# A perceiver block on one core: the later part of the prologue moved into the first steps of the main block

**Trace summary.** One profiled execution on the slowest core, in us unless ns is written; L12 is line 12 of the kernel. 1 busy time (PEld: TensorE's weight loads), 2 busy tenths in 40 slices (PEclk: granted clock), 3 DMA queues, 4 the chain that ended last, 5 costly groups with the idle time before them and its releaser, 6 DMA issues.

```text
span 810.1 us, 22101 instructions
## 1 busy us (share of the span) xinstructions
PE 715.5 (88%) x7295; PEld 514.8 (64%) x7295; DVE 681.8 (84%) x3005; ACT 597.2 (74%) x2015; POOL 102.8 (13%) x365
## 2 busy tenths in 40 slices
PE   2978775878899999999999999999999977988996
PEld 1546554656666767676777777777777755656652
DVE  5429999998979999999999999999999999723554
ACT  1444787969898888888878788888888786895330
POOL 1000010010111111110212111102020111210100
PEclk9999998989999999999999999999999999999998
DMA  7303410202020202112120202020201010000000
GB/s 266 104 28 118 164 60 2 64 5 71 10 68 14 73 16 67 22 33 56 13 74 11 76 12 75 13 74 13 77 10 20 9 21 9 15 15 3 8 7 17
DMA packets 73897, 36.75 MB, mean 45 GB/s; under 512 B 67305, under 2 KB 69746, under 8 KB 71602
## 3 DMA queue, kind: packets, MB, share of 16 engines
q1 hardware_dynamic: 72336, 34.09, 15.8%
q10 hardware_dynamic: 1442, 1.19, 0.5%
HBM read 25.55 MB, written 4.46 MB: 37 GB/s over the span
## 4 chain that ended last, share of the span: by engine, by line
PE 51%; DVE 29%; ACT 6%; SPq 3%; issue 3%; POOL 0%; DMA 0%; DVEq 0%; ACTq 0%
DVE junk_v L1405 15%; PE expert_ps L913 8%; PE quad_ps L697 7%; PE quad_ps L711 6%; PE quad_ps L755 4%; PE z_ps L807 3%; PE z_ps L828 3%; DVE top L1359 3%; PE quad_ps L913 2%; PE o_ps L768 2%; ACT s_sb L1124 2%; PE quad_ps L734 2%; PE z_ps L856 2%; PE z_ps L789 1%; SPq L499 1%
## 5 line engine op out<-in xcount | busy, mean ns | idle before, releaser
L1405 DVE SCALAR_TENSOR_TENSOR junk_v<-s_sb,tau 128x257 bf16<-128x257 f32 x512 | 221.5, 480 | 1.1
L1124 ACT ACTIVATE s_sb<-s_sb,neg 128x257 f32<-128x257 f32 x256 | 133.6, 536 | 3.9 <-POOL neg L586 3.9
L1116 ACT ACTIVATE junk_a<-s_sb,neg 128x257 bf16<-128x257 f32 x256 | 128.4, 505 | 6.0 <-DVE neg L1439 6.0
L697 PE MATMUL quad_ps<-ctx_sb,wk 128*128 128x257 f32 x448 | 110.5, 390 | 6.8 <-ACT s_sb L1073 6.8
L1359 DVE MAX8 top<-s_sb 128x8 f32<-128x257 f32 x256 | 96.3, 413 | 21.2 <-ACT s_sb L1073 21.2
L1405 DVE SCALAR_TENSOR_TENSOR junk_v<-s_sb,low 128x257 bf16<-128x257 f32 x256 | 109.6, 482 | 0.6
L913 PE MATMUL expert_ps<-f_w_exp,f_xt 128*128 128x512 f32 x192 | 96.8, 627 | 0.3 <-ACT f_xt L1187 0.3
L697 PEld LDWEIGHTS quad_ps<-ctx_sb,wk 128*128 128x128 f32 x448 | 83.5, 197 | 18.8 <-ACT s_sb L1073 6.9
L711 PE MATMUL quad_ps<-wv,ctx_sb 128*128 128x256 f32 x352 | 87.7, 392 | 1.3 <-ACT a_t L1081 1.3
L1081 ACT ACTIVATE a_t<-quad_ps 128x512 f32<-128x512 f32 x128 | 70.0, 604 | 18.4 <-PE quad_ps L755 18.0
L755 PE MATMUL quad_ps<-ident,s_sb 128*128 128x128 f32 x512 | 69.7, 281 | 14.0 <-issue 6.1
(11 more groups left out here) (191 smaller groups left out, 1298.3 us busy)
## 6 DMA issues: line engine op xcount, KB each, us to landing
ctx_sb<-in_ctx_t SPq DMA_DIRECT2D x16, 1028.0 KB, 5.1
x_sb<-in_x SPq DMA_DIRECT2D x4, 512.0 KB, 6.4
queries<-q_t SPq DMA_DIRECT2D x4, 512.0 KB, 3.6
q_bd<-queries SPq DMA_DIRECT2D x128, 16.0 KB, 1.8
f_w_exp<-in_w_exp SPq DMA_DIRECT2D x1, 2048.0 KB
al_wide<-al_t SPq DMA_DIRECT2D x128, 1.0 KB
out_x<-f_acc SPq DMA_DIRECT2D x16, 128.0 KB, 3.4
f_bd<-f_q SPq DMA_DIRECT2D x112, 16.0 KB, 1.9
```

The lines of the kernel that those rows point to most:

```text
L697: mm = nc.tensor.matmul(key_bank(g, m)[:, 0:LK], wk[:, c, m * P:(m + 1) * P], ctx_sb[:, g % 2, b, c, :], start=(c == 0), stop=(c == NC - 1))
L1116: nc.scalar.activation(junk_a[:, r % JUNK, :], s_sb[:, g % 3, r // T, r % T, 0:LK], ACT.Relu, bias=neg4[:, g % 2, r:r + 1], accum_out=f4[: ...
L1124: ins = nc.scalar.activation(row, row, ACT.Relu, bias=neg5[:, g % 2, r:r + 1], accum_out=weight_sum[:, g % 2, r:r + 1])
L1405: newton.post(v.scalar_tensor_tensor(junk_v[:, r % JUNK, :], row, t[:, 0, r:r + 1], row, ALU.is_gt, ALU.mult, accum_out=total[:, 0, r:r + 1]))
```

**Old kernel.**

| what | value |
|---|---|
| time, median of 3 runs | 812.39 us (811.55 to 812.48) |
| the profiled execution's own time | 811.95 us |
| its span | 810.1 us |
| busy share of the span: TensorE (PE), VectorE (DVE), ScalarE (ACT), GpSimd (POOL) | 88%, 84%, 74%, 13% |
| chain that ended last, by engine | PE 51%, DVE 29%, ACT 6% |
| first matmul of the main block / first scores / first threshold pass | 45.48 / 49.37 / 63.91 us |
| median from issue to landing: `ctx_sb`, store of queries, load of spread queries `q_bd` | 5.1, 3.6, 1.8 us |
| granted TensorE clock, mean of the span | 0.979 |

**Computes.**

```python
x = x + xattn(layernorm(x), ctx, ctx)     # 16 heads of 16; Wq, Wk, Wv, Wo with biases; sparsemax
x = x + attn(layernorm(x))                # 16 heads of 16, causal, softmax
x = x + moe(layernorm(x))                 # one expert of 8 for each row, weighted

def xattn(q, k, v):
    qh, kh, vh = heads(q @ Wq + bq), heads(k @ Wk + bk), heads(v @ Wv + bv)
    attn = sparsemax(einsum('bhqd,bhkd->bhqk', qh, kh) * 0.25)
    return merge(einsum('bhqk,bhkd->bhqd', attn, vh)) @ Wo + bo
```

**Change tried.** The prologue keeps only the statistics of all tiles, the normalising, transposing and projecting of the first four tiles (the queries of groups 0 to 3) and their store. The rest moves into the main block. Spreading the queries of groups 0 and 1 is done by the queues of SyncE and ScalarE (half each for group 0). Normalising tiles 4 to 15, the last context row and the bias row come ahead of step -1 on VectorE and TensorE; the transposes of tiles 4 to 15 ahead of and in step -1, `project_last` in step 0, the projections of the later queries in steps 0 and 1. VectorE's addition of the row to all of x, one instruction, stands between the 8th and the 9th maximum of group 0 in step -1. Buffers are borrowed: the normalised tiles lie in the third score buffer, the transposed ones in the experts' weights, which are loaded later. The diff, cut to its core:

```diff
                     sp.dma_start(ctx_sb[:, i], a["ctx_t"][i]).then_inc(ctx_in[i], 16)
-                sp.wait_ge(widened, 1)
-                sp.dma_start(vl_dram, vl_wide[:, :, :]).then_inc(vl_out, 16)
-                for n in range(NG // 4):
-                    sp.wait_ge(q_kept, 2 * n + 2)
-                    sp.dma_start(q_dram[:, G * n:G * n + G].rearrange("p g r q -> p (g r q)"),
-                                 q_t[:, G * n:G * n + G].rearrange("p g c n -> p (g c n)")).then_inc(q_out, 16)
-                    if n == 0:
-                        sp.wait_ge(q_out, 16)
-                        sp.wait_ge(bd_zeroed, 1)
-                        for g in range(2):
-                            spread_first_queries(g)
-                sp.wait_ge(vl_out, 16)
-                sp.wait_ge(q_out, NG // 4 * 16)
+                sp.wait_ge(q_kept, NC)
+                sp.dma_start(q_dram[:, 0:G].rearrange("p g r q -> p (g r q)"), q_t[:, :, :, :].rearrange("p g c n -> p (g c n)")
+                             ).then_inc(q_out, 16)
                 sp.wait_ge(c_in, 32)
...
-                for g in range(NG):
-                    if g % 4 == 0:
-                        dve.wait_ge(x_in[g // 4], 16)
-                    ins = v.bn_stats(stats[:, g, :], x_sb[:, g, :])
-                ins.then_inc(dve_ln, 1)
...
-                dve.wait_ge(normed, NG)
-                v.tensor_tensor(x_sb[:, :, :], x_sb[:, :, :], row[:, :].unsqueeze(1).to_broadcast([P, NG, D]), ALU.add
-                                ).then_inc(row_added, 1)
-                dve.wait_ge(row_added, 2)
...
+                statistics(range(G)).then_inc(dve_ln, 1)
+                roots(0, 0, G)
+                dve.wait_ge(normed, 1)
+                for g in range(G):
+                    v.tensor_scalar(x_n[:, g, :], x_sb[:, g, :], mv[:, g, 0:1], root[:, g:g + 1], ALU.subtract, ALU.mult
+                                    ).then_inc(normed, 1)
+                statistics(range(G, 3 * G))
+                dve.wait_ge(w_in, len(weights) * 16)
+                v.tensor_scalar(bq_s[:, :], bq[:, :], SCALE, None, ALU.mult).then_inc(scaled, 1)
+                for c in range(NC):
+                    v.tensor_copy(bv_b[:, c, :], bv[:, c:c + 1].to_broadcast([P, P]))
+                statistics(range(3 * G, NG)).then_inc(dve_ln, 1)
+                roots(1, G, NG)
+                dve.wait_ge(c_in, 32)
+                v.tensor_reduce(head_mask[:, :], ident[:, :].rearrange("p (h d) -> p h d", d=DH), AX.X, ALU.add).then_inc(normed, 1)
+                dve.wait_ge(normed, G + 3)
...
+                nc.scalar.activation(root[:, 0:G], inv[:, 0:G], ACT.Sqrt).then_inc(root_made, 1)
+                for g in range(G):
                     act.wait_ge(turned, g + 1)
+                    nc.scalar.activation(x_nt[:, :, g * P:(g + 1) * P], turned_ps[:, g, 0:2 * P].rearrange("p (c n) -> p c n", c=NC),
                                          ACT.Copy).then_inc(kept, 1)
+                act.wait_ge(scaled, 1)
+                for m in range(NC):
+                    act.wait_ge(q_made, m + 1)
+                    nc.scalar.activation(q_t[:, :, m, :], q_ps[:, m, :].rearrange("p (g n) -> p g n", g=G), ACT.Identity,
+                                         bias=bq_s[:, m:m + 1], scale=SCALE).then_inc(q_kept, 1)
+                act.wait_ge(inv_made, 2)
+                nc.scalar.activation(root[:, G:NG], inv[:, G:NG], ACT.Sqrt).then_inc(root_made, 1)
...
+                for g in range(G):
+                    pe.wait_ge(normed, g + 2)
                     for c in range(NC):
+                        mm = nc.tensor.transpose(turned_ps[:, g, c * P:(c + 1) * P], x_n[:, g, c * P:(c + 1) * P], ident[:, :])
                     mm.then_inc(turned, 1)
...
+        borrowed = w_exp[:, :, :].rearrange("p c n -> p (c n)")
+        x_nt = [borrowed[:, n * NC * G * P:(n + 1) * NC * G * P].rearrange("p (c n) -> p c n", c=NC) for n in range(3)]
+        x_n = s_sb[:, 2].rearrange("p b t w -> p (b t w)")
+        q_later = [view.rearrange("p (g c n) -> p g c n", g=G, c=NC) for view in (
+            q_t[:, :, :, :].rearrange("p g c n -> p (g c n)"), borrowed[:, 3 * NC * G * P:4 * NC * G * P], borrowed[:, 0:NC * G * P])]
...
-                        sp.dma_start(q_bd[at:at + DH, g % 2, :, j * LQ:(j + 1) * LQ], qv[at:at + DH]).then_inc(bd_in[g % 2], 16)
+                        if g or at < P // 2:
+                            sp.dma_start(q_bd[at:at + DH, g % 2, :, j * LQ:(j + 1) * LQ], qv[at:at + DH]).then_inc(bd_in[g % 2], 16)
...
+                sp.wait_ge(q_out, 16)
+                load_queries(0)
+                load_queries(1)
+                sp.wait_ge(widened, 1)
+                sp.dma_start(vl_dram, vl_wide[:, :, :]).then_inc(vl_out, 16)
...
+                            if name == "w_exp":
+                                continue
...
+                    if k == 1:
+                        for n in range(1, NG // G):
+                            sp.wait_ge(q_kept, NC * n)
+                            sp.dma_start(q_dram[:, G * n:G * n + G].rearrange("p g r q -> p (g r q)"),
+                                         q_later[n - 1].rearrange("p g c n -> p (g c n)")).then_inc(q_out, 16)
+                        sp.wait_ge(q_out, NG // G * 16)
+                        sp.dma_start(w_exp[:, :, :], a["w_exp"]).then_inc(w_exp_in, 16)
+                        sp.wait_ge(vl_out, 16)
...
+                        else:
+                            pe.wait_ge(tiles_kept, (NG - G) // 2)
...
+                def last_values():
+                    for c in range(NC):
+                        mm = nc.tensor.matmul(o_ps[0:B, 0:D], last_in[:, c, :], wv[:, c, :], start=(c == 0), stop=(c == NC - 1))
+                    mm.then_inc(lv_made, 1)
+                    for c in range(NC):
+                        nc.tensor.matmul(e_ps[:, 0:D], bv_b[:, c, :], wo[:, c, :], start=(c == 0), stop=False)
+                    nc.tensor.matmul(e_ps[:, 0:D], ones[:, :], bo[:, :], start=False, stop=True)
+                    for m in range(NC):
+                        for c in range(NC):
+                            mm = nc.tensor.matmul(e_ps[:, D + m * B:D + (m + 1) * B], wv[:, c, m * P:(m + 1) * P], last_in[:, c, :],
+                                                  start=(c == 0), stop=(c == NC - 1))
+                    mm.then_inc(lt_made, 1)
+                def turn_tiles(i):
+                    pe.wait_ge(normed, 2 * i + 2)
+                    if i < 2:
+                        pe.wait_ge((widened, lt_spread)[i], 1)
+                    else:
+                        pe.wait_ge(tiles_kept, i - 1)
+                    for j in range(2):
+                        for c in range(NC):
+                            at = (2 * i + j) * D + c * P
+                            mm = nc.tensor.transpose((o_ps, e_ps)[i % 2][:, c * D + j * P:c * D + (j + 1) * P], x_n[:, at:at + P], ident[:, :])
+                    mm.then_inc(tiles_made, 1)
+                def project_last(i):
+                    if i == 0:
+                        pe.wait_ge(lt_spread, 1)
+                        pe.wait_ge(tiles_kept, (NG - G) // 2)
+                    else:
+                        pe.wait_ge(u_kept, i)
+                    for r in (2 * i, 2 * i + 1):
+                        c, n = r // G, r % G
+                        mm = nc.tensor.matmul(o_ps[:, (r % 2) * D:(r % 2 + 1) * D], vl_heads[:, c, n * 16:(n + 1) * 16, :].rearrange("p b h -> p (b h)"),
+                                              wo[:, c, :], start=True, stop=True)
+                    mm.then_inc(u_made, 1)
+                def later_queries(i):
+                    if i == 0:
+                        pe.wait_ge(u_kept, NG // G)
+                    else:
+                        pe.wait_ge(q_kept, i)
+                    n, m = i // NC, i % NC
+                    for c in range(NC):
+                        mm = nc.tensor.matmul(o_ps[:, :], wq[:, c, m * P:(m + 1) * P], x_nt[n][:, c, :], start=(c == 0), stop=(c == NC - 1))
+                    mm.then_inc(q_made, 1)
...
+                    else:
+                        pe.wait_ge(q_kept, NC * (NG // G - 1))
...
+                        if k == -1:
+                            turn_tiles(b + 2)
+                        if k == 0 and b < 2:
+                            project_last(2 * b)
+                        if k == 0 and b >= 2:
+                            later_queries(b - 2)
+                        if k == 1:
+                            later_queries(b + 2)
...
+                        if k == 0 and b < 2:
+                            project_last(2 * b + 1)
...
                 key(0, 0, 0)
                 key(0, 0, 1)
+                last_values()
+                turn_tiles(0)
+                turn_tiles(1)
...
+                def spread_first_queries():
+                    act.wait_ge(q_out, 16)
+                    for at in range(P // 2, P, DH):
+                        j = at // DH % 2
```

(156 more changed lines are left out.)

37 lines of the change are left out of this document (8 added, 29 removed).

**Predicted.** Start-up was taken to set the pace until 63.91 us, then VectorE to be the chain until about 150 us. Terms: 812.4 - 21 + 2 + 1.5 = about 795 us, range 789 to 804.

**Outcome.** Faster: a run takes 2.5% less time than it did.

The changed kernel takes 791.71 us (median of 4 runs, 788.97 to 794.88) against 811.97 us for the kernel before: ratio 0.9752, 95% interval 0.9706 to 0.9798, about 20 us less. The profiled execution took 794.88 us, with a span of 793.1 us against 810.1.

What follows compares the result with a forecast made beforehand.

Steps and rivals of the forecast that it cites:

- The start of the main block: End of the prologue: with 12 of 16 tiles out of the wait, the main block starts near 20 us.
- The store of the queries: Prologue: the one query store left lands near 20 us, and the main block starts near then.
- VectorE's second chain of roots: Prologue: VectorE's statistics and both root chains end near 18 us.
- The first scores: Start of the main block: first scores at 28.5 us against 49.37, 21 us earlier.
- VectorE's spreading of the last row: Before the first scores: TensorE's 22 small last-row matmuls and VectorE's spreading still to do, so scores at 28.5 us.
- Step -1: Transposes and their copies add about 0.45 us to each of four batches; 19 us of the lead remain.
- The addition: Step -1, between maxima that wait about 1.8 us a batch for scores: its 4.42 us are nearly hidden.
- The moved projections: Steps 0 and 1: some 11 us more for TensorE, mostly absorbed by its idle time; 1.5 us charged.
- VectorE as the chain until about 150 us: From the first threshold pass on, VectorE is the chain until about 150 us.
- the forecast way to the slower side: TensorE's 11 us backlog, the 4.4 us addition and some 6 us of buffer waits all show: about 813 us; slower 0.04.

**Why the prediction was right.**

**The main cause.** The main block starts 25.0 us earlier (first key matmul at 20.51 us, before at 45.48), because the two program blocks meet once 4 of 16 tiles have become queries and not all. Of that 7.0 us go to the moved normalising, transposing and last-row work in step -1, the first step of the main block, ahead of the first threshold pass, which starts 18.0 us earlier (45.91 against 63.91). In a second profile of the changed kernel 5.4 us went there and the lead was 20.4 us (threshold work at 42.04 against 62.44); 1.4 us of this lead is the clock and not the change, as its first eight key matmul rows took 1.98 us at full clock, those of the kernel before 3.34 at half. The lead goes to the end. Putting 27 us of delay back ahead of the main block, with the rest of the change kept, made the kernel 26.4 us slower than the change and 0.87% slower than the kernel before.

**The start of the main block**, predicted at 20 us, was 20.5, though by another way, so the agreement is partly luck. The store of the queries was to land near 20 and let the main block start; it was issued at 18.88 and took 2.6 us to land, so the main block began ahead of its landing. What the first block did end with is VectorE's second chain of roots, forecast to end near 18. VectorE waited 3.4 us for ScalarE's second square root, which stood behind the copies of the queries, and these waited for eight rows of projection matmuls that took 6.51 us, against 3.83 us for the first eight of the kernel before: by these durations TensorE was at the lower of its levels of 1.2 and 2.4 GHz for most of them. The profile lists a granted clock of 1.00 there, so only the durations show it. The Trainium skill, "TensorE: Matmul & The Clock Gate", Part 1, warns that the clock events of a trace can be unreliable; this stretch agrees.

**The first scores**, predicted at 28.5 us, came at 30.2: the key matmuls ran at half clock (3.53 us, 1.98 in the second profile, which had its first scores at 27.8), and then TensorE waited for VectorE's spreading of the last row, which the forecast had. **Step -1** was to take 0.45 us more a batch; 3.58 us between scores against 3.20 is 0.38.

**The addition** of the bias row to all of x, 4.4 us, was forecast to be nearly hidden, and was wholly: with the addition moved behind the maxima the threshold work came 4.33 us later. There VectorE's waits of 2.18 us for each batch's scores are seen, two of which the addition fills. The Trainium skill, "VectorE: DVE Perf Modes", in the section on the TRN2 errata, gives (N + 151) / 0.96 ns for an fp32 addition of two tensors, by estimate 4.42 us for 4096 elements; the traces have 4.40 and 4.42.

**The moved projections** were charged 1.5 us for 11 us of TensorE's work, with TensorE's idle time as the reason. The 11 us left out the four pairs of matmuls for the last context row, which moved too, some 4 us. The charge fits the runs all the same: some 14 us of spare work of the same kind at the same places of the kernel before changed its time by a ratio of 0.9985 (0.9948 to 1.0022), that is by 1.8 us more at most. The reason was only half of it. What took up most of the work is one wait: in the kernel before ScalarE waited 5.41 us for the thresholds of group 1, as TensorE and ScalarE had run ahead of VectorE. The moved work delays these two by 6 to 8 us and that wait goes. What took up the rest is not shown; with the spare work a stretch at half clock behind that wait was gone as well (granted clock 0.83 before, 1.00 then, from 120 to 140 us). Little is left after that: doubling the projections, 10.5 us more of TensorE's work, delayed the last group's thresholds by 7.5 us and the kernel by 9.7 us, though VectorE's threshold work of group 2 came only 1.3 us later. The forecast had VectorE as the chain until about 150 us. By the profiles it is the chain until 171.9 us in the kernel before and until 153.8 in the changed one. But that does not say how much room the other engines have: with the projections doubled the chain runs over TensorE and ScalarE, and VectorE waits 5.20 us for the first output of the cross attention (155.52). So the forecast way to the slower side, a backlog of TensorE that shows, was near: with twice the projections half the gain is gone.

**The sum.** Predicted 795 us, measured 791.7 us, and 795.6 us in a second set of runs (795.56 against 814.44). The difference of 3.3 us is not traced to one term: the profiled execution, at 794.88 us, is at the prediction, and the faster ones had a higher mean clock (788.97 us at 0.989). What they did otherwise stays open, since no profile of them was taken.

**What to carry to other kernels.**

Where a first block makes all tiles ready and the second needs only a few to start, count what the first step of the second block waits for, and move the rest to where an engine waits. Look not at an engine's idle share but for the one wait that the moved work can fill, and at its length: here some 14 us of TensorE's work, which delayed its later work by 6 to 8 us, went for the most part into one wait of 5.4 us at next to no cost, and of the next 10.5 us most was paid for. That an engine is not on the chain does not tell how much more it can take; an experiment that adds work there does. A long VectorE operation can be free between two pieces of work that arrive more slowly than they are used up: here 4.4 us filled two waits of 2.18 us.

**What the runs showed of the hardware.**

The half-clock stretches differ between executions of one kernel and are worth as much as small changes: the same first eight key rows took 3.53 us in one execution and 1.98 us in another, and four executions spread over 5.9 us in the order of their mean granted clock (0.980 to 0.989). With the start put off by 27 us TensorE stood idle for 28.87 us; the granted clock was 0.50 from 30 to 45 us and 0.64 from 45 to 55, where it began again. With the spare work in its wait TensorE did not drop to half clock between 120 and 140 us (1.00, before 0.83). That a filled wait keeps the clock up is not shown by this: with the projections doubled ScalarE's wait was gone too, and the granted clock was 0.91 from 100 to 120 us.
